# First load: c in rows turned by TensorE, x and weights in parts; FP4 stage: signs ahead of magnitudes, a copy moved from GpSimd to ScalarE

## The diff under test

In the first stage c is loaded in rows by four DMAs, one transpose on TensorE puts it into PSUM, and exp and the product for silu read it there; x comes in four DMAs with a semaphore each, and TensorE waits for each part ahead of its first group; each layer's modulation weights have a semaphore of their own. In the FP4 stage ScalarE makes every sign ahead of the magnitude; for the hidden values the third copy of the item before stands between the two; and the copy of h to `h_fixed` is made by ScalarE, not by GpSimd.

```diff
--- before.py
+++ after.py
@@ -72,7 +72,7 @@
             return ctx.enter_context(nc.sbuf_tensor(name, shape, dt))
 
         xin = sb("xin", [P, TT, P])
-        cT = sb("cT", [P, LAYERS, B])
+        c_rows = sb("c_rows", [LAYERS * B, P])
         silu = sb("silu", [P, LAYERS, B])
         den = sb("den", [P, LAYERS, B])
         wmod = sb("wmod", [P, LAYERS, 6 * P])
@@ -81,6 +81,9 @@
         graw = sb("graw", [P, LAYERS, 2, B])
         ps_x = ctx.enter_context(nc.psum_tensor("ps_x", [P, 2, 4, P], F32))
         ps_m = ctx.enter_context(nc.psum_tensor("ps_m", [P, LAYERS * 6 * B], F32))
+        ps_c = ctx.enter_context(nc.psum_tensor("ps_c", [P, LAYERS * B], F32))
+        cT = ps_c[:, :].rearrange("p (l b) -> p l b", l=LAYERS)
+        PARTS = 4
         x_flat = core.x[:, :, :].rearrange("p b s -> p (b s)")
         mods = ps_m[:, :].rearrange("p (l m b) -> p l m b", l=LAYERS, m=6)
         groups = TT // 4
@@ -88,18 +91,19 @@
 
         @block.sync
         def _(sp):
-            sp.dma_start(xin[:, :, :], T["L0_attn_x"].rearrange("b (t p) d -> p (b t) d", p=P)).then_inc(sg["x_in"], 16)
+            x_rows = T["L0_attn_x"].rearrange("b (t p) d -> p (b t) d", p=P)
+            for k in range(PARTS):
+                part = slice(k * TT // PARTS, (k + 1) * TT // PARTS)
+                sp.dma_start(xin[:, part, :], x_rows[:, part, :]).then_inc(sg[f"x_in{k}"], 16)
             for l in range(LAYERS):
-                sp.dma_start(wmod[:, l, :], T[f"L{l}_wmod"]).then_inc(sg["w_in"], 16)
+                sp.dma_start(wmod[:, l, :], T[f"L{l}_wmod"]).then_inc(sg[f"w_in{l}"], 16)
 
         @block.scalar
         def _(act):
             for l in range(LAYERS):
-                with nc.allow_non_contiguous_dma("small"):
-                    act.dma_start(cT[:, l, :], T[f"L{l}_c"].rearrange("b d -> d b")).then_inc(sg["c_in"], 16)
-
-            act.wait_ge(sg["c_in"], 16 * LAYERS)
-            nc.scalar.activation(den[:, :, :], cT[:, :, :], ACT.Exp, scale=-1.0).then_inc(sg["exp"], 1)
+                act.dma_start(c_rows[l * B:(l + 1) * B, :], T[f"L{l}_c"]).then_inc(sg["c_in"], 16)
+            act.wait_ge(sg["c_turned"], 1)
+            nc.scalar.activation(den[:, :, :], cT, ACT.Exp, scale=-1.0).then_inc(sg["exp"], 1)
 
         @block.gpsimd
         def _(pool):
@@ -116,16 +120,19 @@
         @block.tensor
         def _(pe):
             pe.wait_ge(sg["ident"], 1)
-            pe.wait_ge(sg["x_in"], 16)
+            pe.wait_ge(sg["c_in"], 16 * LAYERS)
+            pe.transpose(ps_c[:, :], c_rows[:, :], core.ident[0:LAYERS * B, 0:LAYERS * B]).then_inc(sg["c_turned"], 1)
             for g in range(groups):
+                if g % (groups // PARTS) == 0:
+                    pe.wait_ge(sg[f"x_in{g // (groups // PARTS)}"], 16)
                 if g >= 2:
                     pe.wait_ge(sg["x_copied"], g - 1)
                 for t in range(4):
                     last = pe.transpose(ps_x[:, g % 2, t, :], xin[:, 4 * g + t, :], core.ident[:, :])
                 last.then_inc(sg["x_turned"], 1)
             pe.wait_ge(sg["silu"], 1)
-            pe.wait_ge(sg["w_in"], 16 * LAYERS)
             for l in range(LAYERS):
+                pe.wait_ge(sg[f"w_in{l}"], 16)
                 for m in range(6):
                     last = pe.matmul(mods[:, l, m, :], wmod[:, l, m * P:(m + 1) * P], silu[:, l, :], start=True, stop=True)
             last.then_inc(sg["mods"], 1)
@@ -137,7 +144,7 @@
             dve.wait_ge(sg["dve"], 1)
             nc.vector.reciprocal(den[:, :, :], den[:, :, :]).then_inc(sg["dve"], 1)
             dve.wait_ge(sg["dve"], 2)
-            nc.vector.tensor_tensor(silu[:, :, :], cT[:, :, :], den[:, :, :], ALU.mult).then_inc(sg["silu"], 1)
+            nc.vector.tensor_tensor(silu[:, :, :], cT, den[:, :, :], ALU.mult).then_inc(sg["silu"], 1)
             for g in range(groups):
                 dve.wait_ge(sg["x_turned"], g + 1)
                 nc.vector.tensor_copy(x_flat[:, 4 * g * P:4 * (g + 1) * P],
@@ -700,13 +707,14 @@
         self.low = sb(name + "_low", [P, blocks, 16])
         self.blocks = blocks
 
-    def act(self, act, n, src, ready):
+    def act(self, act, n, src, ready, between=lambda: None):
 
         nc, sg, name = self.nc, self.sg, self.name
         act.wait_ge(ready, n + 1)
         wait(act, sg[name + "_done"], n)
+        nc.scalar.activation(self.sign[:, :, :], src, ACT.Sign).then_inc(sg[name + "_sign"], 1)
+        between()
         nc.scalar.activation(self.mag[:, :, :], src, ACT.Abs).then_inc(sg[name + "_mag"], 1)
-        nc.scalar.activation(self.sign[:, :, :], src, ACT.Sign).then_inc(sg[name + "_sign"], 1)
 
     def pool(self, pool, n):
         sg, name = self.sg, self.name
@@ -832,23 +840,14 @@
             pool.wait_ge(sg["w_in"], 16 * (2 * IT + 1))
             pool.sem_inc(sg["w_ready"], 1)
 
-            def fixed(n, j):
-                wait(pool, sg["h_turned"], n - 1)
-                pool.tensor_copy(h_fixed[:, j, :], ln.h[:, bass.ds(n, 1), :].rearrange("p b s -> p (b s)")).then_inc(sg["h_fixed"], 1)
-
             def first():
                 qw.pool(pool, 0)
-                pool.wait_ge(sg["h"], B // 2)
-                fixed(0, 0)
-                fixed(1, 1)
                 qx.pool(pool, 0)
 
             def item(n, j, nxt=2):
                 qh.pool(pool, n)
                 if nxt:
                     qx.pool(pool, n + 1)
-                if nxt == 2:
-                    fixed(n + 2, j)
 
             run(pool, first, item)
 
@@ -926,6 +925,10 @@
         @block.scalar
         def _(act):
 
+            def fixed(n, j):
+                wait(act, sg["h_turned"], n - 1)
+                act.copy(h_fixed[:, j, :], ln.h[:, bass.ds(n, 1), :].rearrange("p b s -> p (b s)")).then_inc(sg["h_fixed"], 1)
+
             def tokens(n):
                 act.wait_ge(sg["h_turned"], n + 1)
                 wait(act, sg["qx_done"], n)
@@ -952,9 +955,9 @@
                 wait(act, sg["hid"], n)
                 nc.scalar.activation(gate[:, :, :], ps_g[:, :, 0:I], ACT.Silu).then_inc(sg["silu"], 1)
 
-            def hidden_turned(n):
+            def hidden_turned(n, tiles=range(IT)):
                 wait(act, sg["out"], n)
-                for t in range(IT):
+                for t in tiles:
                     act.wait_ge(sg["qh_taken"], IT * n + t + 1)
                     act.copy(hidT[0:rows[t], t, :], ps_t[0:rows[t], 0:S]).then_inc(sg["hidT"], 1)
 
@@ -962,15 +965,24 @@
                 qw.act(act, 0, wraw[:, :, :], sg["w_ready"])
                 ln.act(act)
                 act.preload_act_table_set(SILU)
+                act.wait_ge(sg["h"], B // 2)
+                fixed(0, 0)
+                fixed(1, 1)
                 tokens(0)
                 weights()
                 gates(0)
                 tokens(1)
 
             def item(n, j, nxt=2):
+                def last_turned():
+                    if not fresh(n):
+                        hidden_turned(n - 1, range(IT - 1, IT))
+
                 if not fresh(n):
-                    hidden_turned(n - 1)
-                qh.act(act, n, hid[:, :, :].rearrange(blocked, b=16), sg["hid"])
+                    hidden_turned(n - 1, range(IT - 1))
+                qh.act(act, n, hid[:, :, :].rearrange(blocked, b=16), sg["hid"], last_turned)
+                if nxt == 2:
+                    fixed(n + 2, j)
                 if nxt:
                     gates(n + 1)
                 if nxt == 2:
```

## The computation

```python
mod = (_silu(L0_c) @ L0_wmod).reshape(16, 6, 1, -1)      # the same for L1, L2, L3; c is 16 x 128
...
def fp4_quant_dequant(x):                    # blocks of 16 along the last dim
    scale = max(|xb|) / 6, at least 1e-12
    idx = searchsorted(_MID, |xb / scale|)
    return _GRID[idx] * sign(xb) * scale
...
gate = fp4_linear(x, w_gate); y = fp4_linear(x, w_up)    # 352 x 128
return fp4_linear(silu(gate) * y, w_down)
```

## Baseline

| | before |
| --- | --- |
| time, median of 3 | 5423.43 us (5421.27 to 5432.73) |
| profiled execution's own time | 5430.93 us |
| its span | 5429.2 us |
| granted TensorE clock, mean | 0.955 |
| TensorE busy | 4908.1 us (90%) |
| VectorE busy | 3869.8 us (71%) |
| ScalarE busy | 3363.6 us (62%) |
| GpSimd busy | 2656.3 us (49%) |
| FP4 stage, 640 to 840 us: VectorE, TensorE, ScalarE, GpSimd busy | 183.78, 117.97, 58.67, 33.27 of 200 us |

### Profiler output for the unedited kernel

How to read it: one execution, slowest core, us unless ns; L and a number is a source line. 1 busy time by engine, 2 the same in 40 slices (tenths; PEclk the granted TensorE clock), 3 DMA queues, 4 the chain that set the end, 5 groups by cost and what they waited for, 6 DMA issues and landing times. The chain is left out here.

```text
span 5429.2 us, 130392 instructions
## 1 busy us (share of the span) xinstructions
PE 4908.1 (90%) x50569; PEld 3353.0 (62%) x50569; DVE 3869.8 (71%) x6444; ACT 3363.6 (62%) x5923; POOL 2656.3 (49%) x1681
## 2 busy tenths in 40 slices
PE   7888557996999999999999999999999999799897
PEld 4444234664777667776777677667776777577543
DVE  5999796775777767776776777767776777477553
ACT  5776323664666666766666676766676676455444
POOL 4777110002565555555665555556655555366200
PEclk8999777998999999999999999999999999899899
DMA  3121000000000100010001000010001000000020
GB/s 85 62 78 63 4 0 7 2 2 29 12 12 12 31 12 12 12 31 14 12 12 28 14 12 12 16 29 12 11 10 34 12 12 12 14 2 2 24 63 20
DMA packets 76242, 113.89 MB, mean 21 GB/s; under 512 B 22496, under 2 KB 53425, under 8 KB 72049
## 3 DMA queue, kind: packets, MB, share of 16 engines
q1 hardware_dynamic: 67744, 110.60, 7.5%
q10 hardware_dynamic: 8256, 0.03, 0.1%
HBM read 70.38 MB, written 2.49 MB: 13 GB/s over the span
## 5 line engine op out<-in xcount | busy, mean ns | idle before, releaser
L2218 POOL TENSOR_TENSOR lt_qk<-lt_qk,lt_rot 128x1024 f32<-128x1024 f32 x384 | 906.7, 2361 | 204.1 <-DVE lt_rot L2582 204.1
L2228 POOL TENSOR_TENSOR lt_prob<-lt_prob,lt_total 128x1024 f32<-128x1024 f32 x192 | 365.3, 1903 | 1089.7 <-DVE lt_total L2604 1089.7
L2223 POOL TENSOR_TENSOR lt_qk<-lt_qk,lt_rnorm 128x1024 f32<-128x1024 f32 x384 | 726.4, 1902 | 109.6 <-ACT lt_rnorm L2458 102.1
L2265 PE MATMUL lt_ps<-lt_w_qk,lt_xs 128*128 128x512 f32 x1536 | 746.3, 609 | 22.4 <-DMA lt_scales<-in_L_scales 11.3
L2317 PE MATMUL lt_ps<-lt_z,lt_fold 128*128 128x256 f32 x3072 | 678.8, 379 | 1.4 <-ACT lt_z L2486 1.4
L2317 PEld LDWEIGHTS lt_ps<-lt_z,lt_fold 128*128 128x128 f32 x3072 | 583.6, 190 | 121.7 <-ACT lt_z L2486 24.6
L2579 DVE TENSOR_TENSOR lt_qk<-lt_ps,lt_table 128x1024 f32<-128x1024 f32 x384 | 468.8, 1221 | 75.8 <-ACT lt_sq L2448 68.8
L2582 DVE TENSOR_TENSOR lt_rot<-lt_ps,lt_table 128x512 f32<-128x512 f32 x768 | 491.5, 682 | 0.0
L2594 DVE TENSOR_REDUCE lt_nmax<-lt_ps 128x16 f32<-128x1024 f32 x192 | 229.5, 1195 | 361.6 <-PE lt_ps L2285 361.6
L2589 DVE TENSOR_REDUCE lt_norm<-lt_sq 128x16 f32<-128x1024 f32 x384 | 465.1, 1211 | 0.2 <-issue 0.2
L2265 PEld LDWEIGHTS lt_ps<-lt_w_qk,lt_xs 128*128 128x128 f32 x1536 | 271.7, 192 | 251.9 <-issue 245.3
(11 more groups left out here) (409 smaller groups left out, 9872.7 us busy)
## 6 DMA issues: line engine op xcount, KB each, us to landing
mb_bs<-mb_rows SPq DMA_DIRECT2D x16, 1536.0 KB, 7.6
lt_xw<-lt_xw SPq DMA_DIRECT2D x192, 128.0 KB
mb_bs<-mb_rows SPq DMA_DIRECT2D x16, 512.0 KB, 4.3
mo_gate_b<-mo_rows SPq DMA_DIRECT2D x16, 512.0 KB, 5.7
lt_xs<-h SPq DMA_DIRECT2D x96, 64.0 KB, 1.9
lt_w_qk<-in_L_ffn_Wqkv SPq DMA_DIRECT2D x6, 1024.0 KB, 5.2
lt_xs<-h SPq DMA_DIRECT2D x96, 63.8 KB, 1.9
lt_wvT<-in_L_wvT SPq DMA_DIRECT2D x6, 512.0 KB, 7.4
```

Of the source, the lines that this page charges most:

```text
L2218: pool.tensor_tensor(qk[:, u, :, :], qk[:, u, :, :], rot[:, u % 2, :, :], ALU.add).then_inc(sg["added"], 1)
L2223: pool.tensor_tensor(qk[:, u, :, :], qk[:, u, :, :], rnorm[:, u, :, :].to_broadcast([P, H, DH]), ALU.mult).then_inc(sg["qk"], 1)
L2265: last = pe.matmul(AT[u][:, 512 * k:512 * k + 512], xs[:, m.j, c:c + P], w_qk[:, a, 512 * k:512 * k + 512], start=True, stop=True)
```

## Forecast, written ahead of the run

The prediction took a serial chain from the transfers, with the wait for c, to bound the first stage, and VectorE the FP4 stage. Its sum was 5423.4 - 12 - 3 = 5408 us, range 5400 to 5417 us.

## Measured

| | before | after |
| --- | --- | --- |
| time, median of 6 | 5425.73 us (5421.27 to 5432.73) | 5409.61 us (5402.28 to 5411.52) |
| profiled execution's own time | 5430.93 us | 5411.44 us |
| its span | 5429.2 us | 5409.7 us |

What follows compares the result with a forecast made beforehand.

Steps and rivals of the forecast that it cites:

- VectorE's queue stands behind the landing of c: First stage: TensorE stops because VectorE's queue holds the silu of c, which landed only before the exp at 18.92 us.
- 12 us in the sum: First stage: the product ends at about 21.6 us, not 33.6, a gain of 12 us, all on the path.
- x as the pace: First stage: only x's last quarter is left at 12.45 us; its transposes take 1.9 us, freeing TensorE at about 14.4 us.
- its 7.15 us: First stage: length of the modulation product, taken unchanged from the kernel before, so that it ends at about 21.6 us.
- A lower clock in the product: First stage: the product runs at a lower clock, so the gain stays below 0.2%; chance of within 0.2% is 0.27.
- wait for the weights: First stage: the product waits for weights until 16 us, so the gain stays below 0.2%; chance of within 0.2% is 0.27.
- 0.2 us an item: FP4 stage: signs first and the copy of h on ScalarE gain 0.2 us an item, 3 us over 16 items.
- a part of the waiting stays: FP4 stage: GpSimd, started earlier, meets VectorE's small passes, one of which took 0.68 us, so part of the waiting stays.
- the prediction said 1.8: FP4 stage: with signs first, GpSimd starts some 1.8 us earlier.
- The feared way: FP4 stage: GpSimd's earlier pass holds VectorE a pass more per item, 16 x 1.4 = 22 us, giving 5434 us; slower: 0.03.

## Looking back

### Why the prediction was right

The forecast was 5408 us, a gain of 15 us; 5409.6 us were measured, a gain of 16.1 us. The main cause of the gain is the first stage: VectorE got c at 8 us instead of 19 us, and so TensorE no longer stood still behind it. The exp of c starts at 8.05 us, not 18.92, and the next stage at 26.1 us, not 36.4. With this stage changed alone the kernel took 5417.12 us against 5426.19, a ratio of 0.9981 (0.9972 to 0.9991). The FP4 stage changed alone took 5418.14 us, a ratio of 0.9987 (0.9978 to 0.9996).

**c was what the first stage waited for.** The prediction said that VectorE's queue stands behind the landing of c. This was right. With c in rows alone the next stage started at 29.2 us. With x and the weights in parts alone it started at 36.7 us, against 36.4 in the kernel before: the first quarter of x was there at 5.71 us, and TensorE then waited 13.40 us for VectorE. The two parts are not independent, since the parts of x only count once c comes early; then the product starts 2.9 us sooner with them (15.27 against 18.14 us).

**The size of the first stage's gain was 12 us in the sum and 10.3 us in this pair of traces.** Two terms were off. The prediction kept x as the pace: its last quarter was to land at 12.45 us and TensorE to be free at 14.4 us. But in parts all of x was there by about 9.1 us (last issue at 3.35 us, at most 5.7 us to landing), and the start was still set by c, whose wait was shortened and not taken away: c landed at 7.68 us, VectorE's copies began at 9.27 us, and the six remaining groups took 5.2 us, 0.9 us each, of TensorE and VectorE handing over buffers, so the product began at 15.27 us. The product was carried over at its 7.15 us and took 7.98 us, because the granted clock fell to 0.50 some 2.5 us behind its start, against 4.0 us in the kernel before. A lower clock in the product was the prediction's own reason for a smaller gain; it cost only these 0.8 us, because the kernel before loses the clock there too. With the same new first stage, in the kernel where it alone was changed, the product took 5.53 us and the next stage began at 23.3 us, and four traces with the old first stage took 36.4 to 37.6 us. The 12 us lie within what such pairs give, 10.3 to 14.3 us. No wait for the weights is seen: all transfers ended before 16 us, and the product began as soon as TensorE was free.

**The gain was kept.** Nothing behind the first stage gave it back: with the first stage alone changed, the mamba stage took 526.2 us against 527.9, and 9 us remained in the time.

**In the FP4 stage the mechanism was right and the size too small.** The prediction counted 0.2 us an item, 3 us in all. The distance from the first to the last hidden maximum fell from 232.9 to 227.5 us over 15 items, which is 0.36 us each; four traces with the old FP4 code took 232.1 to 232.9 us, two with the new one 227.5 both. VectorE's passes over the input tokens lose less time beside GpSimd: the six that stood long sum to 44.1 us, not 49.8, while VectorE's idle time stayed. As the prediction said, a part of the waiting stays, and it is the larger one: 1.1 us an item, from 1.4. With signs first and ScalarE's third copy moved, and no more, the distance was 228.5 us; with the copy of h on ScalarE alone it was 231.5 us. So the order makes most of it. GpSimd's pass over the hidden signs came some 1.6 us earlier against VectorE's maximum (the prediction said 1.8). When this 1.4 us pass comes early, part of it runs beside that maximum, which kept its 0.42 us; when it comes late, nearly all of it stands beside passes that it holds, one of 0.29 us for 1.36.

The Trainium skill, "SBUF — State Buffer", section "Who interferes with whom", says that VectorE shares a pair of ports with GpSimd as an exclusive lock, that tensor_scalar and two-input passes can be blocked by it, and that a tensor_reduce on this chip never is. By that rule, the trace agrees: the 128x16 tensor_scalar took up to 1.13 us, not 0.17, and the tensor_reduce stayed at 0.41 to 0.42 us in all 16 items.

**The feared way did not happen.** The prediction's way to a slower kernel was one more whole GpSimd pass held against VectorE in each item, 22 us. The scale pass is indeed held for 0.7 us on average (0.91 against 0.17), but it is held in place of the others, not in addition.

**That the total came out within 2 us was partly luck.** In the traces the first stage gave 1.7 us less than its 12 us, and the FP4 stage 5.4 us in the items and 8.3 us in all, more than its 3 us. The two misses go opposite ways, and the stages with the same code moved by up to 4 us between the two traces.

The FP4 stage as a whole shrank by 8.3 us, and 2.9 of these lie outside the stretch from the first to the last hidden maximum. Ahead of it the stage took 51.3 us before and 49.2 after, but 49.9 to 51.3 us in the four traces with the old FP4 code and 49.2 and 50.2 in the two with the new one, which is no clear difference. Behind it the four took 18.2 to 18.8 us and the two 17.3 and 17.4, so about 1 us more is a gain of this code. Which of its lines gives it stays open.

### What to carry to other kernels

Before cutting a big load into parts, look at what stands ahead in the queue of the engine that consumes it: here a 32 KB input, read element by element, held VectorE until 19 us, and parts of x alone moved nothing. Two fixes of one chain should be tried one at a time and together, since the second can be worth nothing without the first. Where GpSimd works beside a saturated VectorE, moving GpSimd's pass in time can gain more than taking work off it (here 4.4 us against 1.4): place it beside passes that keep their duration next to it.

### What the runs showed of the hardware that was not expected

The clock fell under a busy TensorE. In the product of 48 passes with 16 columns each, back to back, the granted clock went from 1.00 to 0.50 in all eight traces of this study's kernels, 1.8 to 5.2 us behind the start of the product. The product took 5.53 us where the clock fell only in its last 0.4 us and 7.15 to 8.60 us elsewhere, with the same instructions. Between two traces with the same first stage the length of the product alone made 2.45 of 2.8 us. What sets the moment of the fall was not tried.

Small loads landed late beside a large one. The four 8 KB loads of c in rows were issued by ScalarE between 0.8 and 3.0 us, and TensorE could start on them only at 7.68 us, beside 2 MB of x issued by SyncE at the same time; their median from issue to landing was 4.9 us. Later in the same kernel five loads of up to 16 KB had a median of 2.1 us, and one of 16 KB that was issued right behind a load of 896 KB took 5.7 us. No run loads c without x beside it, so that x is the reason is not shown.
